# A graph network on one core: scaled sums in PSUM, GELU in PSUM, five rows in wide VectorE passes, the second layer from the last node, and gathers without bounds checks

## Chip, cores and metric

One core of a Trainium2 chip runs the whole program. The metric is the device time of one execution in microseconds. Engine names: PE is TensorE, DVE is VectorE, ACT is ScalarE, POOL is GpSimd (here it issues indirect DMAs), SP is SyncE (here it issues plain DMAs).

## What is computed

Two layers of a graph network on 100000 nodes of 64 floats and 50000 edges, sorted by destination. The destinations are drawn as 100000 u^2 with u uniform, so low nodes have many edges and high nodes few; sources are uniform.

```python
edge_index = stack([src, dst])
h = maximum(layernorm(x), 0)
x = x + L0(h, ...)      # attention over edges, batch norm over nodes, gelu(out + h)
h = maximum(layernorm(x), 0)
x = x + L1(h, ...)      # out[n] = dis[n] * sum over edges into n, and n itself, of dis[row] * (h @ W)[row], plus b
...
# inside L0
g = leaky_relu(xl[src] + xr[dst] + edge_attr @ W_e)
logits = einsum('ehc,hc->eh', g, att)
alpha = softmax of logits over the edges of each dst
out = segment_sum(xl[src] * alpha, dst) + bias
out = (out - mean(out)) * rsqrt(var(out) + eps) * gamma + beta
return gelu(out + x)
```

## The kernel before, in words

The kernel runs in three stages on the same core.

**Edge stage.** 392 tiles of 128 edges, in 8 blocks of 49 tiles, in order of falling destination (the host reverses the arrays). POOL gathers the rows of x of source and destination, one indirect DMA of 128 rows each, 784 in all (L584); DVE and ACT normalise them, PE multiplies them by the weights (L736 to L748), and at each block's end DVE runs segmented scans over the tile's sums (`finish_block`, L961 to L1042). Beside it DVE takes the statistics of all nodes (`piece_sums`).

**Scatter and dense stage.** When the gathers are issued, POOL scatters the finished sums to `agg` in HBM, 392 indirect DMAs (`scatter_blocks`, L415 to L431), block by block from the last nodes to the first; rows that end no segment have an index out of range and are skipped by the bounds check. Beside it the dense stage runs over 49 chunks of 2048 nodes (16 rows a partition), also from the last nodes to the first. SP loads chunk m of x (`load_x`) and of `agg` (`load_agg`, L533), the latter after as many scattered blocks as `blocks_needed[m]` says (L536; the last chunk needs all 8). All of SP's transfers of this stage stand in one queue, in the order written out in L556 to L564: loads of chunk j + 1, `store_x1` of chunk j - 3, `store_v` of chunk j - 6.

Per chunk: ACT makes h = relu(x * scale + shift) for 15 rows, one instruction each (`rows`, L668), DVE the first row without the maximum (`scale_shift`, L1056). DVE multiplies the sums by the batch norm's scale (L1105) and adds maximum(h, 0) (L1108, `add_sums`). PE writes the bias into `z`, two PSUM buffers, by a matmul of a row of ones (L802), and adds the sum through the identity (L805, `z_sum`). ACT takes the GELU to SBUF (L691), DVE adds x (L1133) and centres the row (L1135, L1137, `make_x1`), ACT squares (L697), PE turns the chunk (L795) and multiplies it by the second weights (L813), ACT and DVE finish `v` (L703, L1124). x1, v and 1/sqrt(degree) go to HBM. The engines run this as a software pipeline, each with its own order by j (L705 to L715, L817 to L823, L1140 to L1152).

**Second layer.** After a barrier of all engines. Nodes lie in 98 banks of 8 tiles of 128, edges in 392 tiles in order of rising destination. A step is one (edge tile, node tile) pair that meet: PE multiplies a one-hot matrix of destinations with the gathered rows of v and adds to the bank's PSUM (L1345). Steps go in 148 batches of 8, each step being two matmul records of the profile (2368). The tables of which tile and bank a step has are made on the chip (`step_tables`, L874). POOL gathers the rows of v, 392 indirect DMAs in groups of 8 (L1272), and keeps them all in SBUF. PE waits before each batch for its bank's seed, its group and its one-hot (L1341 to L1343). DVE makes a one-hot per turn (L1376) and finishes at most one bank per turn (L1387, L1389). ACT seeds a bank (L1286) and scales it (L1295). Seven banks are open at a time. SP has one queue: for each bank the loads of seed and x1 six banks ahead (L1234, L1239; the x1 load waits for the store of the bank that had its place, L1238), then the store (L1245).

Of the kernel before, what the change touches and what calls it, by code (L numbers as in the profile page):

```python
# [53 lines left out]
DVE_ROWS = 1  # L54
S_RING = 8
ET = EP // P
NTILES = -(-N // P)
BATCH = 8
OH_RING = 4
BATCHES = -(-(ET + NTILES) // (BATCH * OH_RING)) * OH_RING  # L60
# [5 lines left out]
TILES_BANK = 8  # L66
BANK = TILES_BANK * P
BANKS = -(-N // BANK)
NP = BANKS * BANK
# [19 lines left out]
def build(nc, x, src, dst, ea, W_l, b_l, W_r, b_r, W_e, att, bias, gamma, beta, W2, b2, src_cols,  # L89
          dst_rows, agg, x1t, vt, dist, tabs, out):  # L90
    ctx = ExitStack()
    with ctx:
# [53 lines left out]
        blocks_needed = sb("blocks_needed", [1, CHUNKS], I32)  # L146
        att_b = sb("att_b", [P, D])
# [89 lines left out]
        with nc.Block() as block:  # L237
# [18 lines left out]
            @block.gpsimd  # L256
            def _(pool):
                pool.memset(ident[:, :], 0.0).then_inc(ident_zero, 1)
                pool.wait_ge(ident_zero, 1)
                pool.affine_select(out=ident[:, :], in_=ident[:, :], compare_op=ALU.not_equal, fill=1.0,  # L260
                                   base=0, pattern=[[-1, P]], channel_multiplier=1).then_inc(ident_zero, 1)
                pool.iota(chunk_first[:, :], pattern=[[-CHUNK, CHUNKS]], base=(CHUNKS - 1) * CHUNK,
                          channel_multiplier=0).then_inc(chunks_known, 1)
                pool.wait_ge(chunks_known, 1)
                pool.memset(chunk_first[:, 0:1], N - CHUNK).then_inc(chunks_known, 1)
                pool.iota(row_n, pattern=[[1, ET]], base=0, channel_multiplier=0).then_inc(chunks_known, 1)
# [7 lines left out]
                pool.wait_ge(ident_zero, 2)  # L274

            @block.vector
            def _(dve):
# [14 lines left out]
                dve.wait_ge(chunks_known, 7)  # L292
# [122 lines left out]
        def scatter_blocks(pool, stored, stored_blocks, block_ready):  # L415


            def finished(j):

                pool.wait_ge(stored[j % 2], 16 * TILES * (j // 2 + 1))  # L420
                pool.sem_inc(stored_blocks, 1)
            for j in range(BLOCKS):
                pool.wait_ge(block_ready, j + 1)
                for t in range(TILES):
                    a = j * TILES + t
                    pool.indirect_dma_start(  # L426
                        agg, bass.IndirectOffsetOnAxis(ap=row_i[:, a:a + 1].bitcast(U32), axis=0),
                        rec[:, a, 0:ROW], None, bounds_check=N - 1, oob_is_err=False).then_inc(stored[j % 2], 16)
# [28 lines left out]
        sum_made = sem("sum_made")  # L457
# [30 lines left out]
        with nc.Block() as block:  # L488
# [85 lines left out]
            def _(pool):  # L574
                with pool.Fori(0, BLOCKS) as k:
                    for g in range(GROUPS):
# [3 lines left out]
                        for t in range(GROUP):  # L580
                            for side in range(2):
# [5 lines left out]
                                    bounds_check=N - 1, oob_is_err=False).then_inc(gathered[s], 16)  # L587
# [4 lines left out]
                for c in range(STEP_COLS):  # L592
                    pool.indirect_dma_start(
                        step_rows[:, c * P:(c + 1) * P], None, dst_rows,
                        bass.IndirectOffsetOnAxis(ap=step_i[:, c:c + 1].bitcast(U32), axis=0),
                        bounds_check=ET - 1, oob_is_err=False).then_inc(step_rows_in, 16)
# [3 lines left out]
            def _(act):  # L600
# [118 lines left out]
            def _(pe):  # L719
# [68 lines left out]
                pe.wait_ge(vecs_copied, 1)  # L788

# [36 lines left out]
            def _(dve):  # L826
# [47 lines left out]
                def step_tables():  # L874
# [3 lines left out]
                    dve.tensor_copy(last_tile, last_i)  # L878
# [16 lines left out]
                    dve.tensor_scalar(step_base[:, :], at_j[:, 0:STEP_COLS], float(P), None, ALU.mult)  # L895
                    dve.tensor_scalar(at_j[:, ASK:ASK + 1], at_j[:, ASK:ASK + 1], -1.0, None, ALU.add)
                    dve.drain()
                    dve.tensor_scalar(whole_j[:, 0:STEP_COLS], at_j[:, 0:STEP_COLS], float(NTILES - 1), None, ALU.min)
# [6 lines left out]
                    dve.tensor_scalar(po, steps_i, TILES_BANK - 1, None, ALU.bitwise_and)  # L905
# [138 lines left out]
                def scale_shift(m):  # L1044
# [149 lines left out]

        clamped = "the step tables are clamped where they are made"
# [7 lines left out]
        with nc.Block() as block:  # L1203
            @block.sync
            def _(sp):
# [22 lines left out]
                def bank_rows(table, b):  # L1228
                    return table[b * BANK:(b + 1) * BANK, :].rearrange("(t p) c -> p t c", p=P)
# [6 lines left out]
                def load_x1(b):  # L1236
                    if b >= XS_RING:
                        sp.wait_ge(out_stored[b % XS_RING], 16 * (b // XS_RING))  # L1238
                    sp.dma_start(t3(x1_of(b), D), bank_rows(x1t, b)).then_inc(x1_in[b % XS_RING], 16)  # L1239

                def store(b):
                    sp.wait_ge(added, sp.value_load(done_tab[0:1, b:b + 1], min_val=1, max_val=TURNS))
                    whole = min(TILES_BANK, (N - b * BANK) // P)
                    rest = min(N - b * BANK, BANK) - whole * P
                    sp.dma_start(out[b * BANK:b * BANK + whole * P, :].rearrange("(t p) c -> p t c", p=P),  # L1245
                                 t3(x1_of(b), D)[:, 0:whole, :]).then_inc(out_stored[b % XS_RING], 16)
                    if rest:
                        sp.dma_start(out[b * BANK + whole * P:N, :],
# [10 lines left out]
                for s in range(XS_RING):  # L1259
                    sp.wait_ge(out_stored[s], 16 * (len(range(s, BANKS, XS_RING)) + (s == (BANKS - 1) % XS_RING)))  # L1260

            @block.gpsimd
            def _(pool):
# [5 lines left out]
                for g in range(MSG_GROUPS):  # L1269
                    for t in range(MSG_GROUP):  # L1270
# [4 lines left out]
                            bounds_check=N - 1, oob_is_err=False).then_inc(msg_in[g % MSG_RING], 16)  # L1275
# [5 lines left out]
            def _(act):  # L1281
# [6 lines left out]
                def scale(b):  # L1288
# [3 lines left out]
                    for t in range(TILES_BANK):  # L1292
                        at = bank_of(acc, b)[:, t * D:(t + 1) * D]
                        n = b * TILES_BANK + t
# [131 lines left out]
```

## Time and profile before

| | us |
|---|---|
| median of 3 runs | 2319.85 (2315.97 to 2320.12) |
| the profiled execution's own time | 2315.57 |
| its span, first to last instruction | 2313.7 |
| busy: PE 61%, weight loads 48%, DVE 68%, ACT 49%, POOL 72% of the span | |
| POOL L584, 784 gathers | 809.9 |
| POOL L426, 392 scatters | 441.7 |
| POOL L1272, 392 gathers | 390.9 |
| PE L1345, 2368 matmuls | 525.1 |

The span covers the first to the last instruction of the core. Busy is the time in which an engine had an instruction at work. Waiting, register and DMA-issuing instructions of SP are not counted as busy. A line L12 is line 12 of the kernel before. In rows, "out<-in" names the buffers, "x3" is a count, and "[0.30 <-issue]" the idle time ahead and what ended it.

### The profile page before, as it was taken

The page shows a single profiled execution, that of the slowest core. Times are in us where ns is not written, and L with a number is a line of the kernel's source. Part 1 is how long each engine was busy: PE and PEld are TensorE (multiplying, and loading weights), DVE is VectorE, ACT ScalarE, POOL GpSimd, SP SyncE. Part 2 cuts the span into 40 slices and gives each one's busy share as a digit, 9 for nine tenths or more (in the row PEclk, how much of TensorE's full clock was granted, in tenths as well). Part 3 has the DMA queues.
Part 4 walks back from the last instruction along what each step waited for, and adds up shares of the span by engine and source line. Part 5 has one row for each costly group of instructions (what it writes and reads, how often), then busy time and mean ns, then how long its engine had stood idle before and what let it go on. Part 6 is the DMA issues. An engine that isn't in the chain of part 4 may idle for free. (4 is left out here: it accounts for less than half of the span.)

```text
span 2313.7 us, 34739 instructions
## 1 busy us (share of the span) xinstructions
PE 1406.6 (61%) x7037; PEld 1099.7 (48%) x7039; DVE 1581.8 (68%) x4551; ACT 1129.8 (49%) x2952; POOL 1654.5 (72%) x1592
## 2 busy tenths in 40 slices
PE   1331625344251625444488888888535789999998
PEld 1220514233140423233345555554335689999998
DVE  5547676674857667585699999998543566666766
ACT  1442626354351626343399999999201234444444
POOL 6777777777777777777777777777377777777500
PEclk9665867667585867666677777888655555555555
DMA  6431413233241423121367777775453467788875
GB/s 89 98 84 44 122 35 103 74 92 83 55 121 26 121 53 103 46 64 25 99 206 222 235 228 218 227 224 160 150 89 67 103 135 161 169 181 188 177 169 116
DMA packets 445814, 287.07 MB, mean 124 GB/s; under 512 B 363298, under 2 KB 394384, under 8 KB 445682
## 3 DMA queue, kind: packets, MB, share of 16 engines
q1 hardware_dynamic: 388455, 237.18, 37.5%
q0 software_dynamic: 50496, 48.42, 10.3%
q10 hardware_dynamic: 6730, 0.21, 0.7%
q14 instruction: 110, 0.89, 0.1%
q8 instruction: 23, 0.38, 0.1%
HBM read 172.85 MB, written 116.72 MB: 125 GB/s over the span
## 5 line engine op out<-in xcount | busy, mean ns | idle before, releaser
L584 POOL DMA_INDIRECT work<-in_x,idx_stage x784 | 809.9, 1033 | 250.0 <-issue 238.6
L1345 PE MATMUL ps<-rec,work 128*128 x2368 | 525.1, 423 | 101.0 <-POOLq L1268 64.8
L1345 PEld LDWEIGHTS ps<-rec,work 128*128 128x128 f32 x2368 | 511.5, 331 | 115.3 <-issue 114.3
L426 POOL DMA_INDIRECT agg<-rec,row_i x392 | 441.7, 1127 | 119.4 <-issue 118.8
L1272 POOL DMA_INDIRECT rec<-vt,edge_tab x392 | 390.9, 997 | 120.1 <-issue 113.2
L737 PE MATMUL ps<-ident,work 128*128 128x128 f32 x392 | 85.0, 383 | 464.7 <-ACT work L625 464.6
L625 ACT ACTIVATE work<-work,small 128x64 f32<-128x64 f32 x784 | 265.8, 426 | 125.5 <-DVE small L850 125.5
L737 PEld LDWEIGHTS ps<-ident,work 128*128 128x128 f32 x392 | 65.2, 196 | 476.3 <-ACT work L625 476.3
L1295 ACT ACTIVATE ps<-ps,rec 128x64 f32<-128x64 f32 x784 | 168.2, 303 | 240.4 <-PE ps L1345 238.4
L1376 DVE TENSOR_TENSOR work<-ps,norm_x 128x1024 f32<-128x1024 f32 x152 | 185.8, 1222 | 126.8 <-PE ps L1345 117.4
L675 ACT ACTIVATE work<-work,nw 128x64 f32<-128x64 f32 x735 | 248.3, 427 | 0.6 <-DVEq L1052 0.6
L1387 DVE TENSOR_TENSOR work<-ps,work x152 | 105.1, 692 | 106.6 <-ACT ps L1295 92.0
L742 PE MATMUL ps<-w_ea,ea_t 114*128 114x512 f32 x224 | 147.3, 799 | 6.4 <-ACT ea_t L642 6.3
L1286 ACT ACTIVATE ps<-work 128x512 f32<-128x512 f32 x98 | 60.0, 612 | 184.4 <-DMA work<-vt 146.0
L805 PE MATMUL ps<-work,ident 128*128 128x512 f32 x196 | 142.9, 869 | 11.0 <-DVE work L1108 11.0
L813 PEld LDWEIGHTS ps<-w,work 128*128 128x128 f32 x784 | 119.2, 233 | 56.7 <-issue 52.1
L829 DVE COPY idx_stage<-edge_tab 128x7 int32 (+1 forms) x63 | 11.2, 179 | 190.1 <-DMA work<-in_x,idx_stage 167.6
L813 PE MATMUL ps<-w,work 128*128 128x128 f32 x784 | 117.5, 314 | 16.8 <-DVE work L1124 16.8
L802 PE MATMUL ps<-w_ea,ones 1*128 1x512 f32 x196 | 126.5, 775 | 0.7 <-DVEq L1099 0.7
L746 PEld LDWEIGHTS ps<-w_h,work 128*128 128x128 f32 x784 | 105.9, 207 | 22.0 <-issue 13.2
L1389 DVE TENSOR_TENSOR work<-work,ps 128x512 f32 x152 | 104.6, 688 | 11.3
L326 DVE BATCH_NORM_STATS2 statd<-work 128x6 f32<-128x64 f32 x784 | 104.1, 211 | 6.1 <-DMA work<-in_x 2.4
(218 smaller groups left out, 2189.2 us busy)
## 6 DMA issues: line engine op xcount, KB each, us to landing
work<-in_x SPq DMA_DIRECT2D x98, 512.0 KB, 4.3
agg<-work SPq DMA_DIRECT2D x49, 520.0 KB, 4.5
work<-agg SPq DMA_DIRECT2D x49, 520.0 KB, 4.2
x1t<-work SPq DMA_DIRECT2D x49, 512.0 KB, 5.1
vt<-work SPq DMA_DIRECT2D x49, 512.0 KB
work<-vt SPq DMA_DIRECT2D x98, 256.0 KB
work<-x1t SPq DMA_DIRECT2D x98, 256.0 KB
out_x<-work SPq DMA_DIRECT2D x97, 256.0 KB, 2.9
```

What stands on the lines that cost most here:

```text
L426: pool.indirect_dma_start(agg, bass.IndirectOffsetOnAxis(ap=row_i[:, a:a + 1].bitcast(U32), axis=0), rec[:, a, 0:ROW], None, bounds_check= ...
L584: pool.indirect_dma_start(xg[s][:, a:a + D], None, x, bass.IndirectOffsetOnAxis(ap=idx_stage[s][:, i:i + 1].bitcast(U32), axis=0), bounds_ ...
L625: last = act.activation(hn[:, r * D:(r + 1) * D], xg[s][:, r * D:(r + 1) * D], ACT.Relu, bias=small[g][:, 5, r:r + 1], scale=small[g][:, 4 ...
L675: last = act.activation(hd_of(m)[:, at], xd_of(m)[:, at], ACT.Relu, bias=nw_of(NW_SHIFT, m)[:, r:r + 1], scale=nw_of(NW_SCALE, m)[:, r:r + 1])
L737: last = pe.transpose(ps_t[:, t * P:(t + 1) * P], hn[:, t * P:(t + 1) * P], ident[:, :])
L742: pe.matmul(ps_z[:, a * P:b * P], ea_t[:, :], w_ea[:, a * P:b * P], start=True, stop=False, skip_group_check=True)
L805: last = pe.matmul(z[m % 2][:, a:a + 512], ident[:, :], hd_of(m)[:, a:a + 512], start=False, stop=True)
L813: last = pe.matmul(ps_v[:, j * P:(j + 1) * P], rT[m % 2][:, j * P:(j + 1) * P], w_2[:, :], start=True, stop=True)
L1272: pool.indirect_dma_start(msgs[:, i * D:(i + 1) * D], None, vt, bass.IndirectOffsetOnAxis(ap=src_e[:, i:i + 1].bitcast(U32), axis=0), boun ...
L1295: last = act.activation(at, at, ACT.Identity, scale=dis_t[:, n:n + 1])
L1345: last = pe.matmul(acc[:, bass.ds(to[k], D)], onehot[:, r * OH + k * P:r * OH + (k + 1) * P], msgs[:, bass.ds(of[k], D)], start=False, sto ...
L1376: dve.tensor_tensor(t3(onehot[:, r * OH:(r + 1) * OH], P), over_r(node_no, BATCH), over_c(step_dst[:, bass.ds(t * BATCH, BATCH)], P), ALU. ...
```

## The change

- The product of `add_sums` goes to PSUM, into `z`, and L1108 is gone. PE adds bias and rows onto it with matmuls that don't clear; for that PE opens the four banks once by matmuls (`z_open`). PE now waits for `agg_in_z` ahead of the bias and for `h_made` ahead of the rows.
- GELU is written in place in PSUM, and `make_x1` reads it there.
- `DVE_ROWS` is 5 instead of 1: DVE makes five rows of h by two passes over 320 elements, ACT eleven.
- The second layer runs from the last node to the first: banks, step tables, edges and rows of `dis` are counted from the end.
- The gathers have `bounds_check=None`; the scatter takes its bound from a register loaded once.

```diff
-DVE_ROWS = 1
+DVE_ROWS = 5
...
+LAST_BLOCK = BANKS * TILES_BANK - 1
...
-BATCHES = -(-(ET + NTILES) // (BATCH * OH_RING)) * OH_RING
+BATCHES = -(-(ET + BANKS * TILES_BANK) // (BATCH * OH_RING)) * OH_RING
...
+            last_row = pool.value_load(last_node[0:1, 0:1], min_val=0, max_val=N - 1)
             for j in range(BLOCKS):
...
-                        rec[:, a, 0:ROW], None, bounds_check=N - 1, oob_is_err=False).then_inc(stored[j % 2], 16)
+                        rec[:, a, 0:ROW], None, bounds_check=last_row, oob_is_err=False).then_inc(stored[j % 2], 16)
...
-                                    bounds_check=N - 1, oob_is_err=False).then_inc(gathered[s], 16)
+                                    bounds_check=None).then_inc(gathered[s], 16)
...
-                    act.activation(hd_of(m), z[m % 2], ACT.Gelu).then_inc(gelu_made, 1)
+                    act.activation(z[m % 2], z[m % 2], ACT.Gelu).then_inc(gelu_made, 1)
...
                 pe.wait_ge(vecs_copied, 1)
+                for a in range(0, 2048, 512):
+                    last = pe.matmul(ps[:, a:a + 512], ones[:, :], b_rows, start=True, stop=True)
+                last.then_inc(z_open, 1)
...
                 def z_sum(m):
-                    if m >= 2:
-                        pe.wait_ge(gelu_made, m - 1)
+                    pe.wait_ge(agg_in_z, m + 1)
                     for a in (0, 512):
-                        pe.matmul(z[m % 2][:, a:a + 512], ones[:, :], b_rows, start=True, stop=False)
-                    pe.wait_ge(sum_made, m + 1)
+                        pe.matmul(z[m % 2][:, a:a + 512], ones[:, :], b_rows, start=False, stop=True, skip_group_check=True)
+                    pe.wait_ge(h_made, m + 1)
                     for a in (0, 512):
-                        last = pe.matmul(z[m % 2][:, a:a + 512], ident[:, :], hd_of(m)[:, a:a + 512], start=False, stop=True)
+                        last = pe.matmul(z[m % 2][:, a:a + 512], ident[:, :], hd_of(m)[:, a:a + 512],
+                                         start=False, stop=True, skip_group_check=True)
...
-                    for r in range(DVE_ROWS):
-                        at = slice(r * D, (r + 1) * D)
-                        dve.tensor_scalar(hd_of(m)[:, at], xd_of(m)[:, at], nw_of(NW_SCALE, m)[:, r:r + 1],
-                                          nw_of(NW_SHIFT, m)[:, r:r + 1], ALU.mult, ALU.add)
+                    part = slice(0, DVE_ROWS * D)
+                    mean2 = norm_x[:, 1, m * ROWS:m * ROWS + DVE_ROWS]
+                    h = t3(hd_of(m)[:, part], D)
+                    dve.scalar_tensor_tensor(out=h, in0=over_c(mean2, D), scalar=-0.5, in1=t3(xd_of(m)[:, part], D),
+                                             op0=ALU.mult, op1=ALU.add)
+                    dve.drain()
+                    dve.scalar_tensor_tensor(out=h, in0=h, scalar=0.0, in1=over_c(scale[:, 0:DVE_ROWS], D),
+                                             op0=ALU.max, op1=ALU.mult)
...
-                    dve.tensor_tensor(rows_of(ad[m % 2]), rows_of(ad[m % 2]), over_r(bn_b[:, :], ROWS), ALU.mult)
-                    dve.drain()
-                    dve.wait_ge(h_made, m + 1)
-                    dve.scalar_tensor_tensor(out=t3(hd_of(m), D), in0=t3(hd_of(m), D), scalar=0.0, in1=rows_of(ad[m % 2]),
-                                             op0=ALU.max, op1=ALU.add).then_inc(sum_made, 1)
+                    if not m:
+                        dve.wait_ge(z_open, 1)
+                    dve.tensor_tensor(t3(z[m % 2], D), rows_of(ad[m % 2]), over_r(bn_b[:, :], ROWS), ALU.mult)\
+                        .then_inc(agg_in_z, 1)
                     dve.drain().then_inc(agg_taken, 1)
...
-                    dve.tensor_tensor(xd_of(m), xd_of(m), hd_of(m), ALU.add)
+                    dve.tensor_tensor(xd_of(m), z[m % 2], xd_of(m), ALU.add)
...
+        def first_row(b):
+            return (BANKS - 1 - b) * BANK
...
                 def bank_rows(table, b):
-                    return table[b * BANK:(b + 1) * BANK, :].rearrange("(t p) c -> p t c", p=P)
+                    r = first_row(b)
+                    return table[r:r + BANK, :].rearrange("(t p) c -> p t c", p=P)
...
-                            bounds_check=N - 1, oob_is_err=False).then_inc(msg_in[g % MSG_RING], 16)
+                            bounds_check=None).then_inc(msg_in[g % MSG_RING], 16)
```

## Rows read from the trace of the kernel before

**Rows 1.** Stretches: length, then PE, PEld, DVE, ACT, POOL busy (instructions), clock, DMA, GB/s

```profile
1146.00:1614.00 468.00, 399.00 (x1448) 230.36 (x1448) 427.78 (x555) 426.66 (x899) 369.76 (x323) 0.79 0.71 219
...
2000.00:2150.00 150.00, 144.06 (x652) 140.61 (x652) 105.42 (x124) 69.47 (x270) 114.66 (x117) 0.50 0.82 182
2150.00:2300.00 150.00, 144.79 (x663) 142.26 (x662) 104.03 (x124) 72.33 (x285) 23.83 (x24) 0.50 0.74 163
```

**Rows 2.** POOL by line: busy us, mean ns, idle before and its releasers

```profile
L584 POOL DMA_INDIRECT work<-in_x,idx_stage x784 | 809.9, 1033 | 250.0 <-issue 238.6 <-DVE idx_stage L830 11.4
L426 POOL DMA_INDIRECT agg<-rec,row_i x392 | 441.7, 1127 | 119.4 <-issue 118.8 <-DMA agg<-rec,row_i 0.6
L1272 POOL DMA_INDIRECT rec<-vt,edge_tab x392 | 390.9, 997 | 120.1 <-issue 113.2 <-DMA rec<-vt,edge_tab 6.9
```

**Rows 3.** Waits of SP's queue, 1100 to 1700 us: total, times, longest

```profile
SPq L537 <- POOLq L421: 19.9, 2, 19.7
```

**Rows 4.** Timeline of POOL and DVE, dense stage's end: start, us, instruction, idle before

```profile
1625.59 1.05 POOL L593 DMA_INDIRECT edge_tab<-in_dst_rows,step_i  x1 [2.11 <-DMA agg<-rec,row_i]
...
1592.16 1.22 DVE L1105 TENSOR_TENSOR work<-work,bn_b 128x1024 f32<-128x1024 f32 x1
...
1612.39 1.22 DVE L1105 TENSOR_TENSOR work<-work,bn_b 128x1024 f32<-128x1024 f32 x1
...
1631.43 1.23 DVE L1124 TENSOR_TENSOR work<-ps,nw 128x1024 f32<-128x1024 f32 x1 [16.53 <-DMA vt<-work]
```

**Rows 5.** Timeline of POOL and of PE at the start of layer 2

```profile
1670.29 1.44 POOL L1272 DMA_INDIRECT rec<-vt,edge_tab  x1 [0.50 <-issue]
...
1686.10 3.67 PE L1345 MATMUL ps<-rec,work 128*128 x16 [5.07 <-ACT ps L1286]
...
1714.73 3.67 PE L1345 MATMUL ps<-rec,work 128*128 x16 [6.73 <-POOLq L1268]
```

**Rows 6.** Timeline of PE at the end of layer 2

```profile
2293.07 14.05 PE L1345 MATMUL ps<-rec,work 128*128 x64 [0.22 <-issue]
```

**Rows 7.** Timeline of SP's queue in layer 2

```profile
2185.66 0.38 SPq L1245 DMA_DIRECT2D out_x<-work  x1
...
2190.27 0.38 SPq L1245 DMA_DIRECT2D out_x<-work  x1
```

**Rows 8.** Timeline of all engines in the dense stage, 1302 to 1323 us

```profile
1300.90 1.23 DVE L1124 TENSOR_TENSOR work<-ps,nw 128x1024 f32<-128x1024 f32 x1
1301.16 0.98 POOL L426 DMA_INDIRECT agg<-rec,row_i  x1 [0.31 <-issue]
...
1303.17 1.22 DVE L1133 TENSOR_TENSOR work<-work 128x1024 f32<-128x1024 f32 x1
...
1303.74 1.50 POOL L426 DMA_INDIRECT agg<-rec,row_i  x1 [0.30 <-issue]
...
1307.94 1.22 DVE L1105 TENSOR_TENSOR work<-work,bn_b 128x1024 f32<-128x1024 f32 x1
...
1308.18 1.83 POOL L426 DMA_INDIRECT agg<-rec,row_i  x1 [0.30 <-issue]
```

**Rows 9.** Timeline of DVE and of POOL in the edge stage

```profile
156.49 0.62 DVE L856 SCALAR_TENSOR_TENSOR work<-work 128x448 f32<-128x448 f32 x1 [4.11 <-ACT work L637]
...
156.76 1.23 POOL L584 DMA_INDIRECT work<-in_x,idx_stage  x1 [0.30 <-issue]
```

**Rows 10.** Groups by shape, 1120 to 1760 us: busy us, mean ns, idle before

```profile
L675 ACT ACTIVATE work<-work,nw 128x64 f32<-128x64 f32 x735 | 248.3, 427 | 0.6 <-DVEq L1052 0.6
L805 PE MATMUL ps<-work,ident 128*128 128x512 f32 x196 | 142.9, 869 | 11.0 <-DVE work L1108 11.0
L802 PE MATMUL ps<-w_ea,ones 1*128 1x512 f32 x196 | 126.5, 775 | 0.7 <-DVEq L1099 0.7
...
L1108 DVE SCALAR_TENSOR_TENSOR work<-work 128x1024 f32<-128x1024 f32 x49 | 60.1, 1226 | 3.6
...
L1058 DVE TENSOR_SCALAR work<-work,nw 128x64 f32<-128x64 f32 x49 | 16.5, 338 | 9.7 <-issue 8.9 <-DMA work<-in_x 0.4
```

More of the change, by code:

```diff
@@ L57 @@
 NTILES = -(-N // P)
+TILES_BANK = 8
+BANK = TILES_BANK * P
+BANKS = -(-N // BANK)
+NP = BANKS * BANK
+LAST_BLOCK = BANKS * TILES_BANK - 1
 BATCH = 8
 OH_RING = 4
-BATCHES = -(-(ET + NTILES) // (BATCH * OH_RING)) * OH_RING
+BATCHES = -(-(ET + BANKS * TILES_BANK) // (BATCH * OH_RING)) * OH_RING
 LAG = OH_RING - 1
@@ L65 @@
 assert BATCHES % OH_RING == 0 and TURNS % OH_RING == 0 and TURNS * BATCH <= STEPS
[L66 to L69, printed above, removed]
 ACC = 7
@@ L146, in build @@
         blocks_needed = sb("blocks_needed", [1, CHUNKS], I32)
+        last_node = sb("last_node", [1, 1], I32)
         att_b = sb("att_b", [P, D])
@@ L265, in _ @@
                 pool.memset(chunk_first[:, 0:1], N - CHUNK).then_inc(chunks_known, 1)
+                pool.iota(last_node[:, :], pattern=[[0, 1]], base=N - 1, channel_multiplier=0).then_inc(chunks_known, 1)
                 pool.iota(row_n, pattern=[[1, ET]], base=0, channel_multiplier=0).then_inc(chunks_known, 1)
@@ L274, in _ @@
                 pool.wait_ge(ident_zero, 2)
+                pool.wait_ge(chunks_known, 8)
             @block.vector
@@ L291, in _ @@
                 dve.wait_ge(edges_in, 96)
-                dve.wait_ge(chunks_known, 7)
+                dve.wait_ge(chunks_known, 8)
                 dve.tensor_tensor(same, dst_i[:, :], prev_i[:, :], ALU.is_equal)
@@ L456, in build @@
         agg_taken = sem("agg_taken")
-        sum_made = sem("sum_made")
+        agg_in_z = sem("agg_in_z")
+        z_open = sem("z_open")
         z_made = sem("z_made")
@@ L595, in _ @@
                         bass.IndirectOffsetOnAxis(ap=step_i[:, c:c + 1].bitcast(U32), axis=0),
-                        bounds_check=ET - 1, oob_is_err=False).then_inc(step_rows_in, 16)
+                        bounds_check=None).then_inc(step_rows_in, 16)
                 pool.wait_ge(step_rows_in, 16 * STEP_COLS)
@@ L877, in step_tables @@
                     dve.drain()
-                    dve.tensor_copy(last_tile, last_i)
+                    dve.tensor_scalar(last_tile, last_i, -1.0, float(LAST_BLOCK), ALU.mult, ALU.add)
                     dve.drain()
@@ L894, in step_tables @@
                     dve.drain()
-                    dve.tensor_scalar(step_base[:, :], at_j[:, 0:STEP_COLS], float(P), None, ALU.mult)
+                    dve.tensor_scalar(step_base[:, :], at_j[:, 0:STEP_COLS], -float(P), float(LAST_BLOCK * P), ALU.mult, ALU.add)
                     dve.tensor_scalar(at_j[:, ASK:ASK + 1], at_j[:, ASK:ASK + 1], -1.0, None, ALU.add)
                     dve.drain()
-                    dve.tensor_scalar(whole_j[:, 0:STEP_COLS], at_j[:, 0:STEP_COLS], float(NTILES - 1), None, ALU.min)
+                    dve.tensor_scalar(whole_j[:, 0:STEP_COLS], at_j[:, 0:STEP_COLS], float(LAST_BLOCK), None, ALU.min)
                     dve.tensor_copy(whole_j[:, STEP_COLS:ASK + 1], at_j[:, STEP_COLS:ASK + 1])
@@ L904, in step_tables @@
                     eighth, steps_i = whole_j[:, STEP_COLS:ASK + 1], whole_j[:, 0:STEP_COLS]
-                    dve.tensor_scalar(po, steps_i, TILES_BANK - 1, None, ALU.bitwise_and)
+                    dve.tensor_scalar(po, steps_i, TILES_BANK - 1, TILES_BANK - 1, ALU.bitwise_and, ALU.bitwise_xor)
                     dve.tensor_scalar(seeds, steps_i, 3, None, ALU.arith_shift_right)
@@ L1237, in load_x1 @@
                     if b >= XS_RING:
-                        sp.wait_ge(out_stored[b % XS_RING], 16 * (b // XS_RING))
+                        sp.wait_ge(out_stored[b % XS_RING], 16 * (b // XS_RING + (b % XS_RING == 0)))
                     sp.dma_start(t3(x1_of(b), D), bank_rows(x1t, b)).then_inc(x1_in[b % XS_RING], 16)
@@ L1242, in store @@
                     sp.wait_ge(added, sp.value_load(done_tab[0:1, b:b + 1], min_val=1, max_val=TURNS))
-                    whole = min(TILES_BANK, (N - b * BANK) // P)
-                    rest = min(N - b * BANK, BANK) - whole * P
-                    sp.dma_start(out[b * BANK:b * BANK + whole * P, :].rearrange("(t p) c -> p t c", p=P),
+                    r = first_row(b)
+                    whole = min(TILES_BANK, (N - r) // P)
+                    rest = min(N - r, BANK) - whole * P
+                    sp.dma_start(out[r:r + whole * P, :].rearrange("(t p) c -> p t c", p=P),
                                  t3(x1_of(b), D)[:, 0:whole, :]).then_inc(out_stored[b % XS_RING], 16)
                     if rest:
-                        sp.dma_start(out[b * BANK + whole * P:N, :],
+                        sp.dma_start(out[r + whole * P:N, :],
                                      x1_of(b)[0:rest, whole * D:(whole + 1) * D]).then_inc(out_stored[b % XS_RING], 16)
@@ L1259, in _ @@
                 for s in range(XS_RING):
-                    sp.wait_ge(out_stored[s], 16 * (len(range(s, BANKS, XS_RING)) + (s == (BANKS - 1) % XS_RING)))
+                    sp.wait_ge(out_stored[s], 16 * (len(range(s, BANKS, XS_RING)) + (s == 0)))
             @block.gpsimd
@@ L1293, in scale @@
                         at = bank_of(acc, b)[:, t * D:(t + 1) * D]
-                        n = b * TILES_BANK + t
+                        n = (BANKS - 1 - b) * TILES_BANK + t
                         last = act.activation(at, at, ACT.Identity, scale=dis_t[:, n:n + 1])
@@ L1407 @@
     arrays["edge_attr_16"] = np.concatenate([np.zeros((pad, ED), np.float32), arrays["edge_attr_16"][::-1]])
-    ends = np.concatenate([np.ascontiguousarray(inputs["dst"]), np.full(pad, N, np.int32)])
-    starts = np.concatenate([np.ascontiguousarray(inputs["src"]), np.zeros(pad, np.int32)])
-    arrays["src_cols"] = np.ascontiguousarray(starts.reshape(ET, P).T)
-    arrays["dst_rows"] = ends.reshape(ET, P)
+    arrays["src_cols"] = np.ascontiguousarray(arrays["src"].reshape(ET, P).T)
+    arrays["dst_rows"] = np.ascontiguousarray(arrays["dst"][1:1 + EP].reshape(ET, P))
     nc = bacc.Bacc("TRN2", target_bir_lowering=False, num_devices=1)
```

## Prediction

> **What bounds the kernel now.** I read the table of stretches first [rows 1]. The program has three stages: the edge stage to 1062 us, the scatter of its sums with the dense stage beside it to about 1669 us, and the second layer. In the dense stretch PE, DVE and ACT are all busy for 85 to 91% of 468 us, which looks like the bound. At the end of the second layer PE is busy 145 of 150 us.
>
> Then POOL by line [rows 2]. The edge stage holds 784 gathers, 809.9 us busy and 250.0 us idle before them, so 1060 us of POOL end to end. The 392 scatters take 441.7 + 119.4 = 561 us, and the 392 gathers of layer 2 take 390.9 + 120.1 = 511 us. The idle time is a flat 0.30 us before every instruction, also at each group's first gather, where POOL has two waits and register work more. So POOL paces the edge stage, and what its queue does between two gathers is hidden behind the previous one.
>
> Who ends the dense stage? SP waited 19.7 us once at L537, for the sums of the last blocks [rows 3]. The timeline of the end [rows 4] shows why: the last scatter has landed when POOL goes on at 1625.59, and DVE, which had run without a hole at about 10.1 us a chunk (1592.16 to 1612.39 is two chunks), sits idle 16.53 us before 1631.43, because the store that it waits for is queued on SP behind that wait. So the end of the scatter sets the end of the dense stage, and about 16 us of arithmetic lie in a hole. From 1625.6 to the first gather of layer 2 at 1670.29 [rows 5] the pipeline drains.
>
> In layer 2 the first batch of 16 matmul records is at 1686.10, and the fourth waits 6.73 us for POOL's gathers [rows 5]. Destinations are 100000 u^2, so edges crowd at low nodes, where the kernel begins. With s = sqrt(node/100000), the share of edges up to it is s, and the steps up to it are 392s (edge tiles) + 784s^2 (node tiles). At s near 0 a gather brings one step, at s near 1 five.
>
> **Layer 2 from the last node.** The table has 652 + 663 = 1315 matmuls in the 300 us from 2000 to 2300 [rows 1]: 0.228 us each, 3.65 us a batch of 16. The 148 batches cost 540 us if nothing else holds PE. Before: PE cannot end before the gathers of share s plus the steps left after it: 1683 + 511s + 540(1 - s/3 - 2s^2/3), where 1683 is the first gather and one group of eight (10.4 us) with its landing (2.5 us in the chain of waits). It is greatest at s = 0.46 and gives 2297; the last matmul ends at 2307.12 [rows 6], so the model holds to 10 us. After: 1683 + 511(1 - s) + 540(s/3 + 2s^2/3) is 2194 at s = 0 and 2223 at s = 1, less between. POOL is ahead of PE everywhere, so PE runs through from 1686 to 2226. What follows the last matmul is 6.6 us, as now (2307.1 to 2313.7). That is 81 us less.
>
> The price is that the sparse end, with one bank (8 node tiles, 10 steps, 20 matmuls, 4.56 us) after another, now falls together with the gathers. SP's queue gives one bank per 4.61 us there (2185.66 to 2190.27) [rows 7]: equal. From 2000 to 2150 both traffics ran together, with 652 matmuls against 663 [rows 1]. I allow 4 us. **Term: -77**; bounds -92 (records back to back, 3.47 us a batch) and -60 (every second bank late by half a us).
>
> **Scatter.** A scatter with nothing beside it takes 0.98 us, but the mean is 1127 ns [rows 2, 8]: 57 us of stretching. The timeline shows it in pairs, of which one of each kind stands in [rows 8]: a scatter starting under L1105 or L1133, tensor_tensors with two SBUF inputs, ends 0.85 us after them; one beside L1124, which reads PSUM, takes 0.98. Counted through the timeline, of 48 scatters that meet L1105 46 are stretched, by 37 us together; of 44 that meet L1133, 23, by 14 us. The change makes L1133 read PSUM (gain 14) and drops L1108. L1105 keeps its two SBUF inputs, only its output moves. It adds two scalar_tensor_tensors with two SBUF inputs; that these stretch as well is seen in the edge stage (L856, 0.62 us, a gather of 1.23) [rows 9]. Each is about 0.49 us long, so a gather or scatter meeting one by chance loses 0.1 us in the mean, 9 us over 47 chunks. L1137 has two SBUF inputs too and was missed by luck of phase. Bounds: 20 us less lost on L1105 and nothing new gives -35; all by chance gives (1.22^2 + 1.22^2 + 2 x 0.49^2)/(2 x 1.29) = 1.34 us a chunk, 63 in all: +6. I take L1105 as before, since it is the same instruction at the same place: **-15**.
>
> **Dense arithmetic: 0.** Per chunk DVE loses L1108 (1.226 and a drain of 0.06) and the one-row pass L1058 (0.338), and gains two passes of 320 elements and a drain between them: from 0.62 us at 448 elements and 1.226 at 1024, 0.486 each [rows 9, 10]. 10.1 becomes 9.5 us. ACT loses 4 x 0.338 (248.3/735) = 1.35 us [rows 10]; GELU into PSUM I leave at its price, since it reads PSUM already. PE keeps 0.775 x 4 + 0.869 x 4 [rows 10], but the bias matmuls now stand behind DVE's product instead of beside it. New is a wait of DVE for four bias matmuls once (8 records, 6.2 us). Chunk 47 is reached 28 - 6 = 22 us earlier, at about 1590 instead of 1612; the last scatter has landed at about 1611. All of this lies in the hole; without that cover it would be worth 0.6 us a chunk. In the drain after the scatter L1108 is gone for the last chunk, but product, bias and rows come in series: **+1** (-1.3 to +3).
>
> **Bounds checks: 0.** The unchecked gathers lose a register move each, and the gap of 0.30 us does not depend on such things, as said. Whether an unchecked gather takes less than 1.00 us no row shows. The nearest is the scatter, 0.98 against 1.00, and it does not vary with how many of its rows are out of range; 0.02 x 784 is 13 us, the bound I use. Below zero nothing speaks. The scatters keep their check. The gathers of layer 2 hide behind PE.
>
> **Sum.** -77 - 15 + 1 = -91. The profiled execution is 2315.57 us (span 2313.7), so 2225; the median of the runs is 4.3 us higher, 2319.85, which gives 2229. A measurement of this kernel tells some 0.2%, 4.6 us, from no change.
>
> **Rivals.**
> 1. Unchecked gathers are shorter, by 0.05 us: 784 in the edge stage give 39 us, 2190. For: they are on the path with no hole. Against: the duration is the same for all rows in or out of range.
> 2. TensorE's clock. The granted clock is 0.50 (1.2 GHz) in both stretches of layer 2, with PE busy 144 and 145 of 150 us, and 0.79 in the dense stretch, where wide matmuls ran [rows 1]. If an unbroken start brought 2.4 GHz, PE would fall behind POOL no more and the gathers would bind: end of PE 2194 + 4, 28 us less, 2201. The Trainium skill, TensorE: Matmul & The Clock Gate, Part 1, says that the default is throttled and activity releases the throttle, which speaks for this rival. The trace, busy and still at half clock for these 300 us, speaks against it.
> 3. The bank ring binds, the slower side. Each bank's x1 load waits on SP for the store a ring before, and the next store stands behind it. With the gathers' traffic beside, a bank could take 5.6 us, as the next one after [rows 7] does, instead of 4.56; over the 60 banks of the sparse part +62: 2291. It ends slower than before only if all 98 take over 6.3 us ((2307 - 1686)/98). Against: 4.61 us and 652 matmuls, above.
> 4. The reversal does not do what it says (steps still wait for gathers in the old way): 2306.
>
> **Chances.** Forecast 0.68, rival 1 0.14, rival 2 0.03, rival 3 0.11 (0.03 of it slower than before), rival 4 0.04. The low end is -92 - 33 - 13 = -138, 2180, and takes in part of rival 1; the high end is -60 + 1 + 3, 2263, and takes in the milder part of rival 3. Faster 0.96, same 0.01, slower 0.03.
>
> **What would show it.** Layer 2: PE at 48 of 50 us from the second batch on, no wait for gathers, last gather some 30 us before the last matmul; first batch to last matmul 540 us. Scatter: L426 mean about 1090 ns, L1133's successor beside plain 0.98. Dense: DVE 9.5 us a chunk and a hole still before the last chunk. Edge stage: the same start of the first scatter, 1062.7; if it is earlier, rival 1 is right. A stage end that follows DVE's pace, or PE waits for seeds, would prove me wrong.

## The result and the profile after

Median 2175.14 us (2167.7 to 2178.75) against 2319.98: ratio 0.937, 95% interval 0.934 to 0.940, 145 us less. The forecast was 2229, with a range of 2180 to 2263: the sign was right, but the time lies below the range. The profiled execution has a span of 2173.8 us against 2313.7, 139.9 less.

POOL by line in the changed kernel, with the columns of [rows 2]:

```profile
L590 POOL DMA_INDIRECT work<-in_x,idx_stage x784 | 770.0, 982 | 249.8 <-issue 235.2 <-DVE idx_stage L839 14.6
L431 POOL DMA_INDIRECT agg<-rec,row_i x392 | 416.0, 1061 | 122.2 <-issue 118.5 <-DMA agg<-rec,row_i 3.7
L1289 POOL DMA_INDIRECT rec<-vt,edge_tab x392 | 370.6, 946 | 120.9 <-issue 115.7 <-DMA rec<-vt,edge_tab 5.2
```

Both kinds of gather are 51 ns shorter in the mean, at the same idle time. The scatter, which keeps its check, is 66 ns shorter.

The timeline of POOL where one stage gives way to the next. The first scatter starts at 1022.67. The row at 1562.52 answers to the first of [rows 4], and the last row to the first of [rows 5]:

```profile
1021.42 0.94 POOL L590 DMA_INDIRECT work<-in_x,idx_stage  x1 [0.30 <-issue]
1022.67 1.02 POOL L431 DMA_INDIRECT agg<-rec,row_i  x1 [0.30 <-issue]
...
1562.52 0.99 POOL L599 DMA_INDIRECT edge_tab<-in_dst_rows,step_i  x1 [2.04 <-DMA agg<-rec,row_i]
...
1605.73 1.44 POOL L1289 DMA_INDIRECT rec<-vt,edge_tab  x1 [0.45 <-issue]
```

PE at the start and at the end of layer 2 (timeline):

```profile
1621.71 28.00 PE L1362 MATMUL ps<-rec,work 128*128 x128 [6.66 <-ACT ps L1303]
1650.29 13.91 PE L1362 MATMUL ps<-rec,work 128*128 x64 [0.58 <-DVE work L1393]
...
2139.62 27.55 PE L1362 MATMUL ps<-rec,work 128*128 x127
```

PE starts with eight batches in one run, where before it waited for gathers from the third batch on. The last matmul ends at 2167.2. The list of PE's waits in this layer gives the total, the number and the longest. It has one wait of 0.5 us for POOL, where the kernel before had 64.8 us in 16 waits:

```profile
PE ps L1362 <- issue: 19.9, 30, 1.3
...
PE ps L1362 <- ACT ps L1303: 7.1, 2, 6.7
PE ps L1362 <- DVE work L1393: 2.9, 5, 0.8
...
PE ps L1362 <- POOLq L1285: 0.5, 1, 0.5
```

The kernel before:

```profile
PE ps L1345 <- POOLq L1268: 64.8, 16, 6.8
```

So the 139.9 us divide by place:

| | before | after | difference | forecast |
|---|---|---|---|---|
| first scatter (edge stage) | 1062.7 | 1022.7 | -40.0 | 0 |
| first scatter to last one landed | 562.9 | 539.9 | -23.0 | -15 |
| from there to the first gather of layer 2 | 44.7 | 43.2 | -1.5 | +1 |
| from there to the last matmul | 636.8 | 561.4 | -75.4 | -77 |
| after it | 6.6 | 6.6 | 0 | 0 |

The forecast put the edge stage, the first row, at 0. The price was on record, as rival 1.

DVE at the end of the dense stage (timeline), for [rows 4]:

```profile
1534.13 1.22 DVE L1120 TENSOR_TENSOR ps<-work,bn_b 128x1024 f32<-128x1024 f32 x1
...
1553.27 1.22 DVE L1120 TENSOR_TENSOR ps<-work,bn_b 128x1024 f32<-128x1024 f32 x1
...
1568.44 1.23 DVE L1136 TENSOR_TENSOR work<-ps,nw 128x1024 f32<-128x1024 f32 x1 [13.95 <-DMA vt<-work]
```

Two chunks take 19.1 us, 9.57 each, and DVE's hole at the stage's end is still there, 14 instead of 16.5 us.

Four pairs of DVE and POOL in the dense stage (timeline), for [rows 8]:

```profile
1303.37 0.49 DVE L1071 SCALAR_TENSOR_TENSOR work<-work,nw 128x320 f32<-128x320 f32 x1
1303.42 1.30 POOL L431 DMA_INDIRECT agg<-rec,row_i  x1 [0.30 <-issue]
...
1317.49 1.21 DVE L1145 TENSOR_TENSOR work<-ps,work 128x1024 f32<-128x1024 f32 x1
1318.13 0.98 POOL L431 DMA_INDIRECT agg<-rec,row_i  x1 [0.31 <-issue]
...
1320.11 1.23 DVE L1149 SCALAR_TENSOR_TENSOR work<-nw,work 128x1024 f32<-128x1024 f32 x1
1320.70 1.49 POOL L431 DMA_INDIRECT agg<-rec,row_i  x1 [0.30 <-issue]
...
1323.03 1.22 DVE L1120 TENSOR_TENSOR ps<-work,bn_b 128x1024 f32<-128x1024 f32 x1
1323.78 1.31 POOL L431 DMA_INDIRECT agg<-rec,row_i  x1 [0.30 <-issue]
```

L1145 takes one input from PSUM now, and the scatter beside it takes its 0.98 us. The three instructions with two SBUF inputs stretch theirs, which end 0.84 to 0.86 us after them. Counted through the timeline, the stretching is 31 us instead of 57: 12.9 at L1149, 8.2 at L1120, 5.9 at L1071 and 3.0 in one scatter that meets an instruction of the edge stage.

### The profile page after: what moved, and what is told of

Read it like the earlier page. It is cut to its first block and busy times, and to the rows that moved or that the text cites. A ratio compares the mean times of both kernels' runs of the same rounds, so it can differ in the third digit from the quotient of the medians.

```text
span 2173.8 us, 32985 instructions
## 1 busy us (share of the span) xinstructions
PE 1370.2 (63%) x7045; PEld 1081.4 (50%) x7047; DVE 1550.4 (71%) x4551; ACT 1066.2 (49%) x2756; POOL 1568.7 (72%) x1593
## 5 line engine op out<-in xcount | busy, mean ns | idle before, releaser
L590 POOL DMA_INDIRECT work<-in_x,idx_stage x784 | 770.0, 982 | 249.8 <-issue 235.2
L431 POOL DMA_INDIRECT agg<-rec,row_i x392 | 416.0, 1061 | 122.2 <-issue 118.5
L1289 POOL DMA_INDIRECT rec<-vt,edge_tab x392 | 370.6, 946 | 120.9 <-issue 115.7
L681 ACT ACTIVATE work<-work,nw 128x64 f32<-128x64 f32 x539 | 183.3, 427 | 0.6 <-DVEq L1061 0.6
L810 PE MATMUL ps<-w_ea,ones 1*128 1x512 f32 x196 | 111.8, 695 | 58.8 <-DVE ps L1120 58.7
```

The source lines that it names most:

```text
L431: pool.indirect_dma_start(agg, bass.IndirectOffsetOnAxis(ap=row_i[:, a:a + 1].bitcast(U32), axis=0), rec[:, a, 0:ROW], None, bounds_check= ...
L590: pool.indirect_dma_start(xg[s][:, a:a + D], None, x, bass.IndirectOffsetOnAxis(ap=idx_stage[s][:, i:i + 1].bitcast(U32), axis=0), bounds_ ...
L681: last = act.activation(hd_of(m)[:, at], xd_of(m)[:, at], ACT.Relu, bias=nw_of(NW_SHIFT, m)[:, r:r + 1], scale=nw_of(NW_SCALE, m)[:, r:r + 1])
L1289: pool.indirect_dma_start(msgs[:, i * D:(i + 1) * D], None, vt, bass.IndirectOffsetOnAxis(ap=src_e[:, i:i + 1].bitcast(U32), axis=0), boun ...
```

## Experiments

Ratios are to the kernel before, run beside each; intervals are 95%. What is called "the changed kernel" took 2175.1.

### Which part of the edge stage costs the time: gathers_alone, edge_checked, edge_register

The kernel before, with this edit alone:

```diff
-                                    bounds_check=N - 1, oob_is_err=False).then_inc(gathered[s], 16)
+                                    bounds_check=None).then_inc(gathered[s], 16)
```

> The kernel before with one edit: the 784 gathers of the edge stage without a bounds check. Theory 'check' (an unchecked gather is itself 0.05 us shorter and POOL paces the edge stage): gathers of 0.94 us, first scatter at 1023 instead of 1063, time 2280 (-40). Theory 'other' (the edge stage of the changed kernel starts its scatter early for another reason): first scatter at 1063, time 2320. The gap before each gather stays 0.30 us by both.

The changed kernel with the reverse of it:

> The changed kernel with the check (an immediate bound, so a register move before each) back on the 784 gathers of the edge stage. Theory 'check': gathers of 1.00 us, first scatter at 1063, time 2175 + 40 = 2215. Theory 'other': 2175.

The changed kernel with the check, its bound in a register:

```diff
+                edge_last = pool.value_load(last_node[0:1, 0:1], min_val=0, max_val=N - 1)
                 with pool.Fori(0, BLOCKS) as k:
...
-                                    bounds_check=None).then_inc(gathered[s], 16)
+                                    bounds_check=edge_last, oob_is_err=False).then_inc(gathered[s], 16)
```

> The changed kernel with the check back on the edge stage's gathers, but its bound in a register loaded once, so no register move. If the check inside the gather costs the time: 1.00 us a gather and 2215, as with the moves. If the register move costs it (the rival 'move'): 0.94 us and 2175.

Measured: gathers_alone 2279.48 (0.984, 0.982 to 0.986), edge_checked 2215.39 (0.956, 0.954 to 0.958), edge_register 2215.32 (0.956, 0.954 to 0.958). POOL by line, gathers_alone:

```profile
L584 POOL DMA_INDIRECT work<-in_x,idx_stage x784 | 768.5, 980 | 250.2 <-issue 235.0 <-DVE idx_stage L830 15.3
```

edge_checked:

```profile
L590 POOL DMA_INDIRECT work<-in_x,idx_stage x784 | 812.1, 1036 | 249.9 <-issue 238.6 <-DVE idx_stage L839 11.3
```

edge_register:

```profile
L591 POOL DMA_INDIRECT work<-in_x,idx_stage x784 | 810.1, 1033 | 250.3 <-issue 238.2 <-DVE idx_stage L840 12.1
```

The column to read is the mean: 0.98 us without the check and 1.03 with it, whether the bound is an immediate or in a register. The idle time is 250 us in all three, so the register move is hidden, as forecast. The time of the check is inside the instruction, which the forecast put at nothing. The edit alone gives the old kernel 38 us, and its reverse costs the new one 40: nearly the same price from both sides, and what the gathers lose comes off the end.

### The second layer: forward_layer2, layer2_checked

The changed kernel with the second layer's order as before (the parts of the diff from `first_row` on, the step tables and the host arrays undone):

```diff
-                    dve.tensor_scalar(last_tile, last_i, -1.0, float(LAST_BLOCK), ALU.mult, ALU.add)
+                    dve.tensor_copy(last_tile, last_i)
...
-                    r = first_row(b)
-                    return table[r:r + BANK, :].rearrange("(t p) c -> p t c", p=P)
+                    return table[b * BANK:(b + 1) * BANK, :].rearrange("(t p) c -> p t c", p=P)
```

> The changed kernel with the second layer from the first node again. My model of the prediction with gathers of 1.25 us (490 us for 392): the end of PE is the greatest of 13 + 490 s + 545 (1 - s/3 - 2 s^2/3) = 624 after the first gather, against 561 measured in the changed kernel: +63, time 2238. If the reversal gave nothing (rival 4): 2175.

Measured: 2242.04 (0.967, 0.966 to 0.969), +66.9 over the changed kernel. PE's waits in layer 2:

```profile
PE ps L1356 <- POOLq L1279: 62.5, 16, 6.4
PE ps L1356 <- issue: 18.7, 34, 1.5
```

The waits for gathers are back. The order is worth 67 us by these medians and 75 by place in the table above. By the model of the prediction shorter gathers should help the forward order too, by some 9 us. The profiles don't bear that out. gathers_alone has the old order with checked gathers in this layer, and its first gather and last matmuls are these:

```profile
1628.50 1.15 POOL L1272 DMA_INDIRECT rec<-vt,edge_tab  x1 [0.51 <-issue]
...
2231.00 27.86 PE L1345 MATMUL ps<-rec,work 128*128 x128 [0.56 <-issue]
```

That is 630.4 us, and forward_layer2, with unchecked gathers, has 630.1. The profile of the kernel before has 636.8 for the same code in this layer as gathers_alone, whose profiled execution was 12 us below its median. So executions of the same code differ by some 6 us in this layer, and such a difference can be in the 75 us. What makes it is open.

The changed kernel with the check back on the layer's own gathers:

```diff
-                            bounds_check=None).then_inc(msg_in[g % MSG_RING], 16)
+                            bounds_check=N - 1, oob_is_err=False).then_inc(msg_in[g % MSG_RING], 16)
```

> The changed kernel with the check back on the 392 gathers of layer 2: 1.00 instead of 0.94 us each. Theory (PE is the bound there throughout, POOL has 60 us of lead): no change, 2175. Rival (gathers still pace part of the layer): up to +20, 2195.

Measured: 2175.05 (0.938, 0.935 to 0.942), no change. POOL by line:

```profile
L1289 POOL DMA_INDIRECT rec<-vt,edge_tab x392 | 391.0, 997 | 120.4 <-issue 113.6 <-DMA rec<-vt,edge_tab 6.8
```

20 us more of POOL in the reversed layer cost nothing. It is the same 0.05 us a gather that makes 40 us in the edge stage. PE is the bound in this layer.

### The dense stage: dense_as_before, row_sum_in_psum

The changed kernel with DVE_ROWS, the row pass, `add_sums`, `z_sum`, GELU and `make_x1` as before:

```diff
-DVE_ROWS = 5
+DVE_ROWS = 1
...
-                    act.activation(z[m % 2], z[m % 2], ACT.Gelu).then_inc(gelu_made, 1)
+                    act.activation(hd_of(m), z[m % 2], ACT.Gelu).then_inc(gelu_made, 1)
...
-                    dve.tensor_tensor(xd_of(m), z[m % 2], xd_of(m), ALU.add)
+                    dve.tensor_tensor(xd_of(m), xd_of(m), hd_of(m), ALU.add)
```

> The changed kernel with the dense stage as before (sums in SBUF by DVE, GELU to SBUF, one row on DVE). Theory: the scatter sets the dense stage's end, and the edit acts only through stretched scatters. L431 goes back from 1061 to about 1125 ns in the mean, 25 us in all, and 2200; DVE's pace goes back to 10.1 us a chunk, which alone would cost 0.55 x 47 = 26 us, but 14 of it lie in the hole. Rival, DVE's pace counts in full: both together, 2226.

Measured: 2204.33 (0.950, 0.946 to 0.953), +29.2. POOL by line, and DVE's longest wait (total, times, longest):

```profile
L431 POOL DMA_INDIRECT agg<-rec,row_i x392 | 440.5, 1124 | 125.8 <-issue 118.9 <-DMA agg<-rec,row_i 6.9
```

```profile
DVE work L1129 <- DMA vt<-work: 21.6, 1, 21.6
```

The scatters are back at 1124 ns. With the old arithmetic the hole is not smaller but larger, 21.6 us, since the scatter ends 28 us later. Nothing of DVE's pace came through. All that the dense edits give in the changed kernel is 25 us of shorter scatters and some 4 us of idle time on POOL, most of it waits for landings. The edits were undone together here, so no run tells what each of them gives by itself.

The changed kernel with the row sums in PSUM, in the chunk's own z:

```diff
+                    dve.drain()
                     dve.tensor_tensor(t3(z[m % 2], D), rows_of(ad[m % 2]), over_r(bn_b[:, :], ROWS), ALU.mult)\
...
-                    dve.reduce_sum(nw_of(NW_SUM, m), t3(xd_of(m), D), AX_X)
+                    dve.reduce_sum(z[m % 2][:, 0:ROWS], t3(xd_of(m), D), AX_X)
                     dve.drain()
-                    dve.scalar_tensor_tensor(out=t3(hd_of(m), D), in0=over_c(nw_of(NW_SUM, m), D), scalar=-1.0 / D,
+                    dve.scalar_tensor_tensor(out=t3(hd_of(m), D), in0=over_c(z[m % 2][:, 0:ROWS], D), scalar=-1.0 / D,
```

> The changed kernel with make_x1's row sums written to PSUM (into the chunk's own z, which has been read), so that L1149 has one SBUF input, and a drain more per chunk. Theory 'two SBUF inputs': the 44 scatters that meet L1149, 12.9 us of stretching now, are stretched no more, less the phases that shift: L431 1061 to about 1030 ns, first gather of layer 2 some 12 us earlier, 2163. If an input broadcast from 16 elements does not matter: 2175. Beside it DVE's pace of 9.6 us a chunk comes near the scatter's, the hole of 14 us before the last chunk goes to 2.

Measured: 2168.97 (0.934, 0.933 to 0.936), 6 us less. POOL by line:

```profile
L431 POOL DMA_INDIRECT agg<-rec,row_i x392 | 397.4, 1014 | 124.6 <-issue 118.3 <-DMA agg<-rec,row_i 6.3
```

The mechanism held, and half of the gain came. No scatter was stretched by that line any more, and the last one landed 16 us earlier (1546.7). But the hole is gone: DVE's waits show none for a store. DVE runs through at 9.76 us a chunk at the end, 0.19 more than in the changed kernel, most of which is the added drain. The first gather of layer 2 is only 6.5 us earlier (1599.2). Here DVE's pace has become the bound, and 9 us went to it.

### What else could be had: split_add, scatter_unchecked

The changed kernel with the addition at each block's end in seven parts:

```diff
-                    dve.tensor_tensor(rec[:, blk, 0:D], rec[:, blk, 0:D], t3(wide, D), ALU.add)
+                    for a in range(0, TILES, GROUP):
+                        part = bass.ds(k * TILES + a, GROUP)
+                        dve.tensor_tensor(rec[:, part, 0:D], rec[:, part, 0:D], t3(wide, D)[:, a:a + GROUP, :], ALU.add)
```

> The changed kernel with L1039, the addition of 3136 elements with two SBUF inputs at each block's end, in 7 parts of 448. Theory 'POOL's read waits for the whole DVE instruction': the seven gathers that meet it, 17.5 us of stretching now, and the one scatter, 3.0 us, lose at most 0.6 us each instead of 2.5: -14 us, 2161. If a gather waits until DVE has no work of that kind at all, the parts change nothing: 2175.

Measured: 2158.26 (0.931, 0.927 to 0.934), 17 us less. POOL by line:

```profile
L590 POOL DMA_INDIRECT work<-in_x,idx_stage x784 | 753.1, 961 | 250.0 <-issue 238.6 <-DVE idx_stage L839 11.4
```

The gathers that meet the addition lose 5.5 us in all, where they lost 17.5: POOL gets in between two parts. That is 12 of the 17 us by which the gathers became shorter. Half of the rest is at L868, another DVE instruction with two SBUF inputs, which now meets fewer gathers (5.0 us of stretching, 7.5 before). DVE's addition became 0.4 us longer a block (3.87 for seven parts, 3.42 for one), and nobody waits for it.

The scatter without a check, each row that ends no segment going to a row of its own:

```diff
-                dve.tensor_scalar(skips, is_end[:, :], -SKIP, SKIP, ALU.mult, ALU.add)
+                dve.tensor_tensor(skips, dst_i[:, :], row_i[:, :], ALU.subtract)
                 dve.drain()
+                dve.tensor_tensor(skips, skips, is_end[:, :], ALU.mult)
+                dve.drain()
...
-                dve.tensor_tensor(row_i[:, :], dst_i[:, :], skips, ALU.add)
+                dve.tensor_tensor(row_i[:, :], row_i[:, :], skips, ALU.add)
...
-                        rec[:, a, 0:ROW], None, bounds_check=last_row, oob_is_err=False).then_inc(stored[j % 2], 16)
+                        rec[:, a, 0:ROW], None, bounds_check=None).then_inc(stored[j % 2], 16)
```

(`row_i` starts with a row behind the table for each edge, from NT on; `agg` has that many rows more, and the register with the bound is gone.)

> The changed kernel with unchecked scatters: rows that end no segment go to rows of their own behind the table (15000 more rows are written) instead of out of range. Theory 'check': scatters of 0.93 instead of 0.98 us, -20 us on the scatter; of it the hole before the last chunk (14 us) and what the drain gives come through, so 2155 to 2162. If the time of a scatter is not in the check: 2175. If the additional rows slow the dense stage's transfers: above 2175.

Measured: 2177.62 (0.938, 0.935 to 0.942), no gain, against the 13 to 20 us expected by the theory 'check'. The timeline of POOL:

```profile
1313.40 0.96 POOL L433 DMA_INDIRECT agg<-rec,row_i  x1 [0.30 <-issue]
1314.67 0.97 POOL L433 DMA_INDIRECT agg<-rec,row_i  x1 [0.30 <-issue]
```

An unchecked scatter takes 0.97 us, 0.01 less, where an unchecked gather is 0.05 shorter. It also writes rows that the checked one skips. That the skipping saves time and hides a check of 0.05 us is unlikely: undisturbed scatters of the kernel before take 0.98 us in each of the eight blocks, although the share of skipped rows grows towards the low nodes. The stretching grew by some 4 us, since scatters that follow each other every 1.27 us instead of 1.29 meet the product L1122 at another point. And the loads of the stage land later. The issues of DMAs, changed kernel and this one, with the median us to landing last:

```profile
work<-in_x SPq DMA_DIRECT2D x98, 512.0 KB, 4.0
```

```profile
work<-in_x SPq DMA_DIRECT2D x98, 512.0 KB, 4.7
```

All other versions have 4.0 to 4.3 us here. That the two directions differ is shown; why is open.

### Edits together: split_and_psum_sum, split_psum_rows3, split_rows3

The changed kernel with both edits, then with both and three rows, then with the split addition and three rows:

> The changed kernel with both edits, the addition in 7 parts and the row sums in PSUM. They act in different stages, so the gains add: 2158 - 12 = 2146.

> The same with 3 rows of h on DVE instead of 5: two passes of about 0.35 us instead of 0.49, so DVE's pace is 9.3 us a chunk and scatters that meet L1073 lose 3 us instead of 6; ACT takes two rows more, 0.68 us. If the scatter sets the end still: 2143. If DVE's pace had become the bound in the run beside it, up to 0.27 x 47 = 13 us less: 2133. If ACT's pace binds: slower than the run beside it.

> The changed kernel with the addition in 7 parts and 3 rows on DVE, the row sums in SBUF as in the changed kernel. With 5 rows this took 2158, and there the scatter set the end with a hole on DVE. If only the scatter counts: the passes are 0.28 us a chunk shorter, which lies in the hole, and scatters that meet them lose 3 us less: 2155. If the three rows pay in themselves, as beside the sums in PSUM (8 us): 2150.

For the two with three rows the only further edit is this:

```diff
-DVE_ROWS = 5
+DVE_ROWS = 3
```

Measured: 2156.86 (0.930, 0.928 to 0.932), 2149.08 (0.926, 0.925 to 0.928) and 2148.25 (0.926, 0.924 to 0.929). The gains do not add. With the addition split, the sums in PSUM give 1 us instead of the 12 expected (6 without the split), since DVE's pace is the bound there. Three rows give 8 us beside them, and 10 us without them. In the second case, split_rows3, the scatter still ends the stage, with a hole of 8.8 us; its scatters are shorter:

```profile
L431 POOL DMA_INDIRECT agg<-rec,row_i x392 | 404.4, 1032 | 119.4 <-issue 118.8 <-DMA agg<-rec,row_i 0.6
```

against 415.0 us with five rows (split_add). Of the difference 8 us are scatters that meet the product L1122 at another phase, that is at another point of DVE's chunk (9.8 us of stretching there, 1.8 here), and 3 us the shorter passes. So the gain of three rows is a matter of phase for the most part. split_rows3 and split_psum_rows3 are the fastest versions here, 26 to 27 us below the changed kernel, and nothing separates the two.

## Why the prediction was right and wrong, point by point

**Bounds checks, the step that failed.** The forecast put the term at 0, with 0.02 us a gather as the bound, "by the nearest row". It measured 0.05 us, 784 times on a queue without a hole: -40 us. Two steps of the argument were of unlike strength. That the register move is hidden was read from a row that had more work in the same place, and edge_register confirms it. That the check itself is free was read from checked rows only: all of them, in range or not, had it in. A duration that does not vary with the data bounds what an early exit would save, not what the check itself costs. No row showed an unchecked gather, so the honest bound was wider; rival 1 had 0.05 us and 2190, and 0.14 was too little for it. Rival 1 with the rest of the forecast gives 2190. The other 15 us are 8 of scatter, 2.5 of drain, 1 of the edge stage and 4 to 5 between the profiled execution and the median, less 1.6 of layer 2.

**Layer 2: mechanism right.** -77 forecast, -75.4 measured by place and 67 by forward_layer2, both inside the bounds. PE ran 545.5 us from first batch to last matmul (540 forecast). The last gather starts at 2095.9, 71 us ahead of PE's end, where some 30 were forecast: 20 us of the difference are the shorter gathers, 13 the first group and its landing, which the forecast's 2194 includes, and 5 PE's longer run. For the forward order with shorter gathers the model gave 2238, and 2242 was measured. The bank ring (rival 3) did not bind, and the reversal did what it says (rival 4 falls).

**TensorE's clock (rival 2): falls.** Stretches of the changed kernel, columns as in [rows 1]:

```profile
1650.00:1950.00 300.00, 285.14 (x1295) 279.19 (x1295) 210.42 (x251) 144.97 (x561) 226.52 (x241) 0.50 0.86 193
1950.00:2100.00 150.00, 142.23 (x647) 139.03 (x646) 104.30 (x121) 57.59 (x228) 111.13 (x118) 0.50 0.72 160
```

PE is busy 427 of 450 us, without a pause of over 1.3 us, and the granted clock is 0.50, the lower level, in both. The Trainium skill (TensorE: Matmul & The Clock Gate, Part 1) says that activity releases the throttle. These rows do not show it, and why was not tried.

**Scatter: one part of the mechanism right, most of the gain luck.** -15 forecast, -23.0 measured, inside the bounds of -35 and +6. That L1133 (14 us of stretching) stretches nothing once it reads PSUM held. So did the small price of the new passes (6 us measured, 9 forecast). Taking L1105's 37 us over unchanged did not hold: its successor measured 8.2. And L1137 was not missed in the kernel before. 24 scatters started near its end and lost 0.07 us each, 1.6 us in all, as this one:

```profile
1305.80 1.23 DVE L1137 SCALAR_TENSOR_TENSOR work<-nw,work 128x1024 f32<-128x1024 f32 x1
...
1306.83 1.04 POOL L426 DMA_INDIRECT agg<-rec,row_i  x1 [0.31 <-issue]
```

After the change the same line costs 12.9. These two shifts, 29 us less and 11 more, are the larger part of the -23, and they are a matter of phase: where in DVE's chunk a scatter starts. Scatters start every 1.29 us and a chunk takes 9.6, so each line is met at a point that the sum of both decides. The product costs 9.8 us in split_add, 1.8 with a chunk of 9.3 us (split_rows3) and 16.5 with scatters every 1.27 us (scatter_unchecked). The Trainium skill (SBUF — State Buffer, Who interferes with whom) says that a DVE instruction with two SBUF inputs contends with a GpSimd instruction that reads SBUF. row_sum_in_psum agrees: one input moved to PSUM, 12.9 us of stretching went.

**Dense arithmetic: right.** DVE took 9.57 us a chunk against 9.5 forecast, and all of the gain lies in the hole: dense_as_before has 0.5 us a chunk more and a larger hole. row_sum_in_psum shows the cover used up.

**Sums of the prediction that do not come out.** The scatter's terms, 14 us gained and 9 lost, give -5 and not -15; nothing stands there for the other 10. 784 times 0.02 us is 16 and not 13. With the stated bounds of -92, -35 and -1.3 and this 16, the low end is 2176 and not 2180, which is still 1 us above the measured time. At 3.47 us a batch layer 2 would be 27 us shorter than by the forecast's 3.65, so -92 was too near for its own premise; with a wider bound the range would have held 2175 for a reason that was not at work. The maximum of the model for the kernel before is 2299 and not 2297.

## What to carry to other kernels

Find the queue that has no hole, and price what is inside its instructions as carefully as what is between them: 0.05 us in each of 784 gathers was 40 us on the end there and nothing in a stage where another engine binds. Where no row shows an instruction without the part that is removed, leave the bound wide. When a producer and a consumer run over the same skewed work, start where the consumer has most to do for each piece produced; it gave 67 to 75 us for no work less. Moving one input of a long DVE instruction to PSUM, or cutting it into parts, frees a GpSimd queue that reads SBUF (12.9 and 12 us here). What such a meeting costs depends on the phase of the two engines, so count it again after every change of either pace.

## What the runs showed of the hardware that was not expected

- Without its bounds check a gather of 128 rows was 0.05 us shorter in the mean, for x and for v (undisturbed 1.00 to 0.94 us), a scatter that also wrote the skipped rows 0.01 (0.98 to 0.97).
- With some 15000 more scattered rows beside a dense stage that moves some 230 GB/s the loads of x landed in 4.7 instead of 4.0 us (median).
- Seven additions of 448 elements in place of one of 3136 let POOL in between, for 0.4 us more on DVE.
